# Attention with residual on one core: TensorE's order by halves, and the relu moved from GpSimd to ScalarE

### What is the reference?

```python
q, k, v = (split_heads(x @ W) for W in (W_query, W_key, W_value))   # (head, batch, token, 32)
attn = softmax(einsum('hbqd,hbkd->hbqk', q, k), axis=-1)            # no scale
out = einsum('hbqk,hbkd->hbqd', attn, v)                            # heads side by side: (batch, token, 128)
return relu(out + x @ W_res)
```

### What was edited?

On TensorE, the second half of the transposes goes behind the first halves of q/k and v/residual; ScalarE's copies take the same order. ps_pt is one bank instead of two, and each half of the transposes waits until the half before it has been copied. The relu leaves Pool: ScalarE takes it as an activation in place, at the beginning of its next step (the relu of body i-3 in step i), the store moves one step later with it, and all engines run one step more. Pool's copies to v_diag wait for its adds instead of its relu.

```diff
--- before.py
+++ after.py
@@ -75,7 +75,7 @@
 
 
         ps_so = banks("ps_so", HEADS)
-        ps_qk, ps_vr, ps_pt = banks("ps_qk"), banks("ps_vr"), banks("ps_pt", 2)
+        ps_qk, ps_vr, ps_pt = banks("ps_qk"), banks("ps_vr"), banks("ps_pt")
 
         w_loaded = sem("w_loaded")
         x_loaded = [sem(f"x_loaded{n}") for n in range(2)]
@@ -96,7 +96,7 @@
         block = ctx.enter_context(nc.Block())
 
         def run(step):
-            for i in range(N + 2):
+            for i in range(N + 3):
                 step(i, i % RING)
 
         def run_looped(engine, step):
@@ -132,9 +132,9 @@
                 if has(i + 4):
                     sp.wait_ge(xt_done, i + 3)
                     load(i + 4, n)
-                if has(i - 2):
-                    sp.wait_ge(y_ready, i - 1)
-                    sp.dma_start(out_bodies[i - 2], y[:, n % 2]).then_inc(y_stored[n % 2], 16)
+                if has(i - 3):
+                    sp.wait_ge(y_ready, i - 2)
+                    sp.dma_start(out_bodies[i - 3], y[:, (n + 1) % 2]).then_inc(y_stored[(n + 1) % 2], 16)
 
             for i in range(4):
                 if i >= 2:
@@ -157,14 +157,12 @@
                             attn[:, n % 2, a * HALF:(a + 1) * HALF].rearrange("k t (p j) d -> k j (t p) d", j=2),
                             vr[(n + 2) % RING][:, a, 2:4, :, :, 0:D].rearrange("k j t p d -> k j (t p) d"),
                             ALU.add).then_inc(sum_ready, 1)
-                    pool.wait_ge(sum_ready, halves(i - 2, 1))
-                    nc.gpsimd.tensor_scalar(y[:, n % 2], y[:, n % 2], 0.0, None, ALU.max).then_inc(y_ready, 1)
                 if has(i):
                     pool.wait_ge(vr_ready, halves(i, 1))
                     if has(i - 2):
                         pool.wait_ge(o_done, i - 1)
                     if has(i - 2):
-                        pool.wait_ge(y_ready, i - 1)
+                        pool.wait_ge(sum_ready, halves(i - 2, 1))
                     for j in range(2):
                         for m, seq in enumerate((1 - j, j)):
                             nc.gpsimd.tensor_copy(
@@ -226,12 +224,12 @@
                 return last
 
             def transpose_probs(i, a):
-                if has(i - 1):
-                    pe.wait_ge(pt_ready, halves(i - 1, a))
+                if a == 1 or has(i - 1):
+                    pe.wait_ge(pt_ready, halves(i, a) - 1)
                 for t in range(HALF):
                     for p in range(PAIRS):
                         c, pair = t * PAIRS + p, probs[:, a * HALF + t, p * 2:p * 2 + 2, :].rearrange("q j f -> q (j f)")
-                        last = nc.tensor.transpose(ps_pt[:, a * BANK + c * P:a * BANK + (c + 1) * P], pair, ident[:, :])
+                        last = nc.tensor.transpose(ps_pt[:, c * P:(c + 1) * P], pair, ident[:, :])
                 last.then_inc(pt_done, 1)
 
             def weigh_values(i, n):
@@ -267,11 +265,12 @@
                 if has(i - 1):
                     pe.wait_ge(probs_ready, i)
                     transpose_probs(i - 1, 0)
-                    transpose_probs(i - 1, 1)
                 if has(i + 1):
                     project_qk(i + 1, (n + 1) % RING, 0)
                 if has(i):
                     project_vr(i, n, 0)
+                if has(i - 1):
+                    transpose_probs(i - 1, 1)
                 if has(i + 1):
                     project_qk(i + 1, (n + 1) % RING, 1)
                 if has(i):
@@ -300,20 +299,28 @@
                     vr[n][:, a, :, :, :, 0:D],
                     ps_vr[:, :].rearrange("k (t j p d) -> k j t p d", t=HALF, j=4, p=PAIRS)).then_inc(vr_ready, 1)
 
+            def clip(i, n):
+                act.wait_ge(sum_ready, halves(i, 1))
+                nc.scalar.activation(y[:, n].rearrange("k t c -> k (t c)"), y[:, n].rearrange("k t c -> k (t c)"),
+                                     ACT.Relu).then_inc(y_ready, 1)
+
             def copy_pt(i, a):
                 act.wait_ge(pt_done, halves(i, a))
                 if has(i - 1):
                     act.wait_ge(o_done, i)
-                nc.scalar.copy(probs_t[:, a].rearrange("p c q -> p (c q)"), ps_pt[:, a * BANK:(a + 1) * BANK]).then_inc(pt_ready, 1)
+                nc.scalar.copy(probs_t[:, a].rearrange("p c q -> p (c q)"), ps_pt[:, :]).then_inc(pt_ready, 1)
 
             def step(i, n):
+                if has(i - 3):
+                    clip(i - 3, (n + 1) % 2)
                 if has(i - 1):
                     copy_pt(i - 1, 0)
-                    copy_pt(i - 1, 1)
                 if has(i + 1):
                     copy_qk(i + 1, 0)
                 if has(i):
                     copy_vr(i, n, 0)
+                if has(i - 1):
+                    copy_pt(i - 1, 1)
                 if has(i + 1):
                     copy_qk(i + 1, 1)
                 if has(i):
```

### Where does the old version spend its time?

One profiled execution on the slowest core, in us unless ns is written; L12 is line 12 of the kernel. 1 busy time (PEld: TensorE's weight loads), 2 busy tenths in 40 slices (PEclk: granted clock), 3 DMA queues, 4 the chain that ended last, 5 costly groups with the idle time before them and its releaser, 6 DMA issues.

```text
span 1568.7 us, 77760 instructions
## 1 busy us (share of the span) xinstructions
PE 1546.8 (99%) x32768; PEld 1416.5 (90%) x32768; DVE 1392.5 (89%) x1793; ACT 1094.8 (70%) x1794; POOL 1270.0 (81%) x1804
## 2 busy tenths in 40 slices
PE   7999999999999999999999999999999999999997
PEld 6999999999999999999999999999999999999996
DVE  6989898989898989899989898989898989898995
ACT  4777777777777777777777777767676767676765
POOL 4888888888888888888888888888888888888887
PEclk9999999999999999999999999999999999999999
DMA  3444444444444444444444444444444444444442
GB/s 65 92 86 89 86 88 87 88 87 88 88 87 87 88 87 87 87 87 87 87 87 87 88 87 87 87 88 87 87 88 87 88 87 88 88 87 88 87 89 61
DMA packets 677306, 135.40 MB, mean 86 GB/s; under 512 B 545888, under 2 KB 677216, under 8 KB 677216
## 3 DMA queue, kind: packets, MB, share of 16 engines
q1 hardware_dynamic: 675840, 134.30, 41.5%
q10 hardware_dynamic: 1376, 0.26, 0.1%
HBM read 67.37 MB, written 67.11 MB: 86 GB/s over the span
## 4 chain that ended last, share of the span: by engine, by line
PE 98%; POOL 1%; issue 0%; DVE 0%; DMA 0%; ACTq 0%; ACT 0%; POOLq 0%
PE ps_so L243 18%; PE ps_pt L234 17%; PE ps_so L223 14%; PE ps_qk L199 12%; PE ps_qk L200 8%; PE ps_vr L212 8%; PE ps_qk L201 8%; PE ps_vr L213 8%; PE ps_vr L214 8%; POOL y L155 0%; POOL y L161 0%; DMA w_raw<-in_L_rec_W_res_dram 0%; ACTq L332 0%; POOL v_diag L170 0%; POOLq L40 0%
## 5 line engine op out<-in xcount | busy, mean ns | idle before, releaser
L155 POOL TENSOR_TENSOR y<-attn,vr 128x256 f32<-128x256 f32 x512 | 386.1, 774 | 168.9 <-POOL v_diag L170 164.5
L170 POOL COPY v_diag<-vr 64x264 f32<-64x264 f32 x1024 | 415.8, 406 | 103.9 <-POOL y L161 40.6
L307 ACT COPY probs_t<-ps_pt 128x512 f32<-128x512 f32 x512 | 274.9, 589 | 306.2 <-PE ps_pt L234 306.2
L161 POOL TENSOR_SCALAR y<-y 128x512 f32<-128x512 f32 x256 | 462.0, 1805 | 22.4
L362 DVE TENSOR_REDUCE row_max<-ps_so 128x16 f32<-128x1024 f32 x256 | 313.5, 1225 | 122.0 <-PE ps_so L223 122.0
L292 ACT COPY qk<-ps_qk 128x512 f32<-128x512 f32 x512 | 300.7, 587 | 118.9 <-PE ps_qk L201 98.9
L199 PE MATMUL ps_qk<-x_hi,w_hi 128*128 128x256 f32 x1024 | 338.0, 330 | 11.0 <-DVE x_lo L353 9.8
L299 ACT COPY vr<-ps_vr 128x512 f32<-128x512 f32 x512 | 298.9, 584 | 32.9
L367 DVE TENSOR_TENSOR shifted<-ps_so,row_max 128x1024 f32<-128x1024 f32 x256 | 313.5, 1225 | 8.8
L243 PE MATMUL ps_so<-v_diag,probs_t 128*64 128x66 f32 x8192 | 296.4, 224 | 2.8 <-POOL v_diag L170 2.5
L212 PE MATMUL ps_vr<-w_hi,x_hi 128*128 128x256 f32 x1024 | 290.0, 283 | 0.7 <-ACT vr L299 0.7
(11 more groups left out here) (21 smaller groups left out, 1702.5 us busy)
## 6 DMA issues: line engine op xcount, KB each, us to landing
x_in<-in_r_x_dram SPq DMA_DIRECT2D x1024, 64.0 KB, 2.2
out_dram<-y SPq DMA_DIRECT2D x256, 256.0 KB, 2.3
w_raw<-in_L_rec_W_query_dram ACTq DMA_DIRECT2D x1, 64.0 KB, 2.4
w_raw<-in_L_rec_W_key_dram ACTq DMA_DIRECT2D x1, 64.0 KB, 2.6
w_raw<-in_L_rec_W_value_dram ACTq DMA_DIRECT2D x2, 32.0 KB, 2.7
w_raw<-in_L_rec_W_res_dram ACTq DMA_DIRECT2D x2, 32.0 KB, 2.7
```

What stands on the lines that cost most here:

```text
L155: nc.gpsimd.tensor_tensor(y[:, n % 2, a * HALF:(a + 1) * HALF].rearrange("k t (p j d) -> k j (t p) d", j=2, d=D), attn[:, n % 2, a * HALF: ...
L161: nc.gpsimd.tensor_scalar(y[:, n % 2], y[:, n % 2], 0.0, None, ALU.max).then_inc(y_ready, 1)
L170: nc.gpsimd.tensor_copy(v_diag[n % 2][j * F:(j + 1) * F, seq, :, :, :, j].rearrange("k a t p d -> k a (t p) d"), vr[n][seq * F:(seq + 1) * ...
```

### How fast was the old version?

| | before |
|---|---|
| median of 3 runs | 1569.93 us (1569.81 to 1570.12) |
| the profiled execution's own time | 1570.47 us |
| its span in the profile | 1568.7 us |
| TensorE matmuls busy | 1546.8 us (99%) |
| VectorE busy | 1392.5 us (89%) |
| GpSimd busy | 1270.0 us (81%) |
| ScalarE busy | 1094.8 us (70%) |
| granted TensorE clock | 0.998 |
| chain that ended last | TensorE 98%, of it the transposes (L234) 17% |
| DMA | 86 GB/s over the span |

### What was predicted before the run?

TensorE was taken to set the pace, with one steady hole ahead of the second q/k half. 248 x 0.23 = 57 us off 1570, about 2 us given back: 1515 us, range 1508 to 1535.

### Faster or slower?

New time over old: 0.9639, so faster.

The changed kernel took 1513.31 us (median of 4 runs, 1513.21 to 1513.33) against 1569.99 us before (1569.81 to 1570.12): ratio 0.9639, 95% interval 0.9622 to 0.9656. That is 56.7 us less, faster by 3.6%.

The account below looks back on a forecast made before the run.

Parts of the forecast that it names:

- The bound and the hole: TensorE sets the pace at 6.03 us a body; its only steady hole, ahead of the second q/k half, closes: 0.23 us.
- One hole: On TensorE, the only steady hole is ahead of the second q/k half, waiting for ps_qk's one bank: 0.23 us a body.
- The place in ScalarE's queue: First q/k copy stands behind one copy of transposes, not two, so ends about half a microsecond before it is wanted.
- The relu: Pool loses 1.8 us, off the path; ScalarE gains about 0.55 us within 1.2 us idle a body.
- nearly a body of slack: The store, moved one step later, was said to have nearly a body of slack.
- The sum: Whole kernel: 57 us off 1570, about 2 us given back, giving 1515 us.
- The first term: TensorE's hole ahead of the second q/k half closes: 248 x 0.23 = 57 us off.
- The second term: About 2 us over the run given back to new small waits.
- The other way: VectorE's attn or a costly second switch only moves the hole: 1575 us; no own chance, same 0.04, slower 0.04.
- The second switch between projections and transposes: On TensorE, splitting the transposes adds a switch that might cost 0.25 us, part of the strongest other way.

### Why was the prediction right, and which of its reasons was not?

**The cause.** The kernel before lost 0.21 us in each of 256 bodies because q/k and v/residual have one PSUM bank each. The chain left the first q/k half at 805.68 us; ScalarE's copy began at 805.72 and took 0.59 us; the weight load of the second half began at 806.36, and the second half's first matmul moved the chain on from 806.63, where without a hole it would have done so from 806.40. That is 0.95 us to give a bank back, and TensorE had only the first v/residual half, 0.72 us, to do meanwhile. The rows of before, chain and timeline:

```profile
805.68 0.12 PE ps_vr L212
```

```profile
806.36 0.19 PEld L199 LDWEIGHTS ps_qk<-x_hi,w_hi 128*128 128x128 f32 x1 [0.16 <-ACT qk L292]
```

The change lays half of the transposes, 0.44 us in the chain, between the first halves and the second ones. One place serves both banks, for it lies between the two q/k halves and also between the two v/residual halves: 1.15 us of work in each gap. With the two orders and the transposes' single bank alone the kernel took 1516.03 us against 1570.87, which is 54.8 us or 0.214 a body. With the order of before, but the second halves of both projections in the banks of the transposes, it took 1514.15 us against 1571.21, 57.1 us less, of which 54.3 lie in the bodies and 2.6 at the start: the wait for the bank is the cause, and the order is only one way to cover it.

**The bound and the hole (right).** The prediction said that TensorE sets the pace with one hole of 0.23 us a body ahead of the second q/k half, and that the hole would close. The body went from 6.03 to 5.81 us and the chain stayed on TensorE at 98%.

**One hole (incomplete).** The prediction named only the q/k bank. There were two shortages, one hiding the other: with the second q/k half alone put in another bank, the time stayed at 1569.92 us against 1570.87, and TensorE waited 42.7 us in 256 bodies for the v/residual copy instead. The row of waits of the kernel before, which had v/residual waiting for its copy for only 0.9 us, did not mean that this bank had room: the stop at q/k came in the same gap and covered it. The forecast came out because the moved transposes lie in both gaps; the prediction had asked for that in one of them only, so that here it was lucky. One place later they lie in the v/residual gap alone, and that kernel took 1564.18 us against 1571.21.

**The place in ScalarE's queue (wrong).** The prediction gave as a reason that the first q/k copy would no longer stand behind two copies of transposes, and so end half a microsecond before it is wanted. With ScalarE's order alone changed the kernel took 1570.81 us against 1570.87, and ScalarE stood idle for 0.57 us ahead of that copy, waiting for the projection. The timeline of before had said so: the copy began at 805.72, 0.04 us after the chain had left its projection. What changed is when the bank is wanted, by 0.44 us later: the bank takes 0.95 us to come back and there are now 1.15 us of work, 0.20 us to spare and not half a microsecond. The rows agree: from the copy's end to the weight load it was 0.26 us, where before, with nothing to spare, it was 0.05. In the Trainium skill, PSUM — Partial Sum Buffer, under "Engine vs sequencer instructions", ScalarE's queue is said to be strict FIFO. The trace agrees in that its copies start in the program's order; but here the head of the queue was waiting for data, so the order had no price.

**The relu (free in the body, as said; a gain at the end, missed).** The prediction put the relu into idle time of ScalarE at about 0.55 us and took it off Pool, where it was off the path. It measured 0.63 us on ScalarE, and the idle time ahead of the copies of the transposes fell from 306.2 to 157.2 us over the run. Pool lost 1.8 us a body and that gave the body nothing: over 244 bodies, from one row maximum to another (32.79 to 1451.24 us with the relu on Pool, 32.06 to 1450.66 us in the changed kernel), it is 5.81 us either way. But the sum had about 2 us given back to new small waits, and instead there was more to gain: from the last row maximum to the end of the span it was 16.95 us with the relu on Pool and 14.33 us without. There Pool is the path, with relus of the last bodies between its adds. The prediction also gave the store nearly a body of slack; Pool's adds waited for a store in 7 bodies, 15.9 us in all, and the body stayed at 5.81 us. The relu and the store moved alone gave 3.7 us (1567.19 against 1570.87), 3.1 of it at the end.

**The sum.** Forecast 57 - 2 = 55 us; measured 56.7. In the two profiled executions the spans are 57.2 us apart: 54.2 in 252 bodies, 2.7 at the end, 0.4 at the start. The first term was over by nearly 3 us: the hole was 0.23 us, as the prediction read it, but the rest of the body grew by about 0.01, so that a body gave 0.215. The second term, 2 us given back to new small waits, had the wrong sign, since the end and the start gave 3 us more. The two errors nearly cancel, and that the total is within 2 us of the forecast is in part luck.

**The other way.** The strongest other way was that VectorE would set the pace, since the next scores wait for its attn. Its margin shrank as forecast, from 0.6 to 0.40 us between the end of attn and the next scores, and it held: VectorE was busy for 1392.5 us before and after. The second switch between projections and transposes, for which up to 0.25 us was feared, cost about 0.01: 0.59 and 0.44 us for the halves, 1.02 for both together before.

The Trainium skill, TensorEngine Tiling (Array Packing), under "PSUM Bottleneck", says that after tiling has sped TensorE up fourfold the copy out of PSUM may become what limits. No run here speeds TensorE up in that way. What the trace shows is narrower: in the kernel before ScalarE was busy for only 70% of the span, so it was not the copies' sum that limited, but the time from the end of one projection to the return of its bank.

### What carries over to other kernels?

Where a buffer with one bank is filled, copied out and filled again, compare the whole turn (here 0.04 + 0.59 us of copy, and 0.32 us until TensorE's chain moves on) with the work that lies between the two fillings, for every such buffer in turn. A row of waits shows only the first shortage in a gap, and the next one appears when that is mended; a piece of work that lies in several gaps at once, or a bank that stands empty just then, mends them together. Before blaming an engine's queue for a late copy, look at whether the copy started later than its data came; and when work is moved off an engine that has time to spare in the body, look at the end of the run too, where that engine may be the path.

### What did the runs show of the hardware?

VectorE's subtraction that makes x_lo, the same 128x512 operation, takes longer in the steady state than at the start. Timeline of the kernel before, VectorE and Pool, then at 802.55 us:

```profile
23.61 0.69 DVE L353 TENSOR_TENSOR x_lo<-x_t,x_hi 128x512 fp32r<-128x512 f32 x1
```

```profile
801.55 1.51 POOL L155 TENSOR_TENSOR y<-attn,vr 128x256 f32<-128x256 f32 x2 [0.65 <-POOL v_diag L170]
...
802.55 1.05 DVE L353 TENSOR_TENSOR x_lo<-x_t,x_hi 128x512 fp32r<-128x512 f32 x1
...
803.14 1.81 POOL L161 TENSOR_SCALAR y<-y 128x512 f32<-128x512 f32 x1
```

At 23.61 us Pool was idle, and it took 0.69 us; at 802.55 Pool was at its adds and its relu, and it took 1.05. Pool's relu took 1.81 us there and 1.48 in the last bodies. After the change Pool's copies to v_diag took 468 ns on average where they had taken 406, and 418 with the relu's move alone. That the two engines slow each other is what these rows suggest; no run here kept Pool idle in the steady state to show it, and none of it lay on the path, as the body of 5.81 us with the relu on either engine shows. In the changed kernel, where Pool has no relu, the subtraction still took 1.06 us (at 804.08) beside Pool's adds and its copies.
